# The weighted output bias of an expert mix on GpSimd instead of TensorE, and the sums of two layers in rings

**Trace summary.** One profiled execution on the slowest core, in us unless ns is written; L12 is line 12 of the kernel. 1 busy time (PEld: TensorE's weight loads), 2 busy tenths in 40 slices (PEclk: granted clock), 3 DMA queues, 4 the chain that ended last, 5 costly groups with the idle time before them and its releaser, 6 DMA issues. The chain is left out here.

```text
span 11494.1 us, 109402 instructions
## 1 busy us (share of the span) xinstructions
PE 7345.7 (64%) x22835; PEld 4340.7 (38%) x22835; DVE 5828.7 (51%) x16847; ACT 3436.9 (30%) x7448; POOL 5202.9 (45%) x5326
## 2 busy tenths in 40 slices
PE   1445555555558999997874555555555458777764
PEld 1322222222225556554552222222222345555544
DVE  8945655556565333342244666666666732222234
ACT  1222333323233333332242233333332432222223
POOL 0156666665651000103226556565555555555542
PEclk9766676666669999998986676666766668888987
DMA  3155555555551000002045555555555522222227
GB/s 100 57 172 169 173 169 172 170 169 174 167 174 48 22 22 23 26 26 21 17 94 164 164 170 170 168 172 168 170 165 166 155 76 52 50 52 51 52 77 241
DMA packets 664954, 1336.38 MB, mean 116 GB/s; under 512 B 202515, under 2 KB 401278, under 8 KB 664034
## 3 DMA queue, kind: packets, MB, share of 16 engines
q0 software_dynamic: 238688, 579.40, 20.6%
q1 hardware_dynamic: 399488, 729.67, 17.8%
q10 hardware_dynamic: 26626, 25.65, 0.6%
HBM read 710.23 MB, written 636.81 MB: 117 GB/s over the span
## 5 line engine op out<-in xcount | busy, mean ns | idle before, releaser
L1353 PE MATMUL g1sm_sump<-g_acc,g1sm_to 128*128 128x264 f32 x3520 | 1502.6, 539 | 1309.8 <-DMA f_x<-x 671.7
L1353 PE MATMUL g0sm_sump<-g_acc,g0sm_to 128*128 128x260 f32 x3520 | 1476.4, 531 | 1278.0 <-remote 669.2
L1245 POOL DMA_INDIRECT g_acc<-htab,g1sm_src x1760 | 1736.8, 987 | 1185.1 <-PE g1sm_sump L1353 649.1
L1245 POOL DMA_INDIRECT g_acc<-htab,g0sm_src x1760 | 1725.1, 980 | 1145.4 <-issue 504.1
L1498 DVE TENSOR_TENSOR g_acc<-g_acc 128x256 f32<-128x256 f32 x3520 | 1439.2, 409 | 192.2 <-ACT g_acc L1283 162.2
L1353 PEld LDWEIGHTS g1sm_sump<-g_acc,g1sm_to 128*128 128x128 f32 x3520 | 714.2, 244 | 2045.6 <-issue 1109.8
L1353 PEld LDWEIGHTS g0sm_sump<-g_acc,g0sm_to 128*128 128x128 f32 x3520 | 712.5, 244 | 1982.0 <-issue 1473.4
L801 POOL DMA_INDIRECT re_rerows<-rtab,re_resrc x1024 | 984.0, 961 | 793.6 <-PE f_yp L2569 443.0
L1520 DVE SCALAR_TENSOR_TENSOR g_acc<-g_acc,g0sm_side,g0sm_sump 128x260 f32<-128x260 f32 x1705 | 814.1, 477 | 623.8 <-remote 468.4
L2381 DVE SCALAR_TENSOR_TENSOR g_acc<-f_yp,f_wgt,g_acc 128x256 f32<-128x256 f32 (+1 forms) x784 | 342.8, 479 | 1383.7 <-PE f_yp L2296 1177.6
L1520 DVE SCALAR_TENSOR_TENSOR g_acc<-g_acc,g1sm_side,g1sm_sump 128x264 f32<-128x264 f32 x1705 | 820.6, 481 | 368.1 <-DMA f_x<-x 256.6
(11 more groups left out here) (458 smaller groups left out, 9211.9 us busy)
## 6 DMA issues: line engine op xcount, KB each, us to landing
sums<-g_acc SPq DMA_DIRECT2D x440, 528.0 KB
sums<-g_acc SPq DMA_DIRECT2D x440, 520.0 KB
z<-k_arena SPq DMA_DIRECT2D x96, 512.0 KB
k_arena<-z SPq DMA_DIRECT2D x33, 1024.0 KB
g_acc<-htab,g0sm_src POOLq DMA_INDIRECT x1760
g_acc<-htab,g1sm_src POOLq DMA_INDIRECT x1760
x<-g_acc POOLq DMA_DIRECT2D x48, 512.0 KB, 3.4
re_rerows<-rtab,re_resrc POOLq DMA_INDIRECT x1024
```

The costliest lines, as they stand in the source:

```text
L1245: nc.gpsimd.indirect_dma_start(slot[a][:, u, :], None, table, bass.IndirectOffsetOnAxis(ap=src[a][:, u:u + 1], axis=0)).then_inc(landed[a] ...
L1353: nc.tensor.matmul(sump[u % BANKS][:, 0:W], to[u // LOT % RING][:, u % LOT, :], slot[a][:, u, 0:W], start=True, stop=True).then_inc(summed, 1)
```

**Timings so far.**

| | us |
|---|---|
| median of 3 runs | 11503.01 |
| lowest, highest | 11486.31, 11505.74 |
| the profiled execution | 11495.89 |
| span of its profile | 11494.1 |
| TensorE busy | 7345.7 (64%) |
| VectorE busy | 5828.7 (51%) |
| GpSimd busy | 5202.9 (45%) |
| ScalarE busy | 3436.9 (30%) |

**Computes.**

```python
def _L0_ffn_ref(x, Wr, br, W1, b1, g1, be1, m1, v1, W2, b2, g2, be2, m2, v2, Wo, bo):
    feat = jnp.mean(x, axis=0)
    w = jax.nn.softmax(feat @ Wr + br, axis=-1)
    h = jnp.einsum('bfd,edh->bfeh', x, W1) + b1
    h = jax.nn.relu(_bn(h, g1, be1, m1, v1))
    h = jnp.einsum('bfeh,ehk->bfek', h, W2) + b2
    h = jax.nn.relu(_bn(h, g2, be2, m2, v2))
    y = jnp.einsum('bfeh,ehd->bfed', h, Wo) + bo
    return jnp.einsum('bfed,fe->bfd', y, w)
...
x = x + _L0_gnn_ref(_layernorm(x, axis=-1), edge_index, ...)
x = x + _L0_ffn_ref(_layernorm(x, axis=-1)[None], ...)[0]
```

**Modification.** The bias term is formed by GpSimd, in 8 multiplications and 7 additions over the chunk, and added to the chunk's rows just before the store. `bo` is loaded to all 128 partitions (before: to 8). VectorE waits with the gate weights of a chunk until GpSimd has used those of the chunk before. `acc` holds 4 chunks in the first layer and 24 blocks in the second, used as rings; gathers wait for a free place. VectorE's loop over chunks 19 and 20 is unrolled. The message stages get a buffer of their own where they had used `acc`.

```diff
+HELD = 4
+RING = 24
...
-            self.nc.gpsimd.indirect_dma_start(self.acc[:, b, :], None, self.rows,
+            self.nc.gpsimd.indirect_dma_start(self.acc[:, b % self.acc.shape[1], :], None, self.rows,
...
+                        if n + AHEAD >= RING // 2:
+                            pool.wait_ge(divided, n + AHEAD - RING // 2 + 1)
                         sums.fetch(pool, 2)
...
+                def weigh(i, J=CHUNK):
+                    before = i * (2 * NE - 1)
+                    total = offs[:, 0:J, :]
+                    for e in range(NE):
+                        to = term[e % 2][:, 0:J, :] if e else total
+                        if e == 0:
+                            pool.wait_ge(wgt_ready, i + 1)
+                        nc.gpsimd.tensor_tensor(to, bos[:, e, :].unsqueeze(1).to_broadcast([P, J, DIM]),
+                                                wgt[:, 0:J, e:e + 1].to_broadcast([P, J, DIM]), ALU.mult)\
+                            .then_inc(offs_step, 1)
+                        if e:
+                            pool.wait_ge(offs_step, before + 2 * e)
+                            nc.gpsimd.tensor_tensor(total, total, to, ALU.add).then_inc(offs_step, 1)
+                    pool.wait_ge(offs_step, before + 2 * NE - 1)
+                    pool.sem_inc(offs_ready, 1)
+
                 def store(i, J=CHUNK):
+                    weigh(i, J)
                     pool.wait_ge(ysum_ready, i + 1)
-                    rows = acc[:, bass.ds(i * CHUNK, J), 0:DIM]
+                    rows = part(i, J)
+                    nc.gpsimd.tensor_tensor(rows, rows, offs[:, 0:J, :], ALU.add).then_inc(raised, 1)
+                    pool.wait_ge(raised, i * 2 + 1)
                     pool.dma_start(ov[:, bass.ds(i * CHUNK, J), :], rows).then_inc(stored, 16)
...
+                def follow(i):
+                    if i + AHEAD < NCH:
+                        if i > 0:
+                            pool.wait_ge(lifted_out, 16 * i)
+                        sums.fetch_now(pool, CHUNK if i + AHEAD < NCH - 1 else LAST)
...
                 for half in range(2):
                     order.fetch_seps(pool, half)
                     store(order.chunks + 1 + half)
+                    follow(order.chunks + 1 + half)
                 store(order.chunks + 3)
+                follow(order.chunks + 3)
...
                     layer(h1p, w1s, 0, xT, h1_ready, J)
-                    pe.wait_ge(wgt_ready, i + 1)
-                    for j in range(J):
-                        mm = nc.tensor.transpose(tp[1][0:NE, j, :], wgt[:, j, :], K["ident"][:, :])
-                    mm.then_inc(wT_ready, 1)
-                    pe.wait_ge(wT_copied, i + 1)
-                    for j in range(J):
-                        if j % 2 == 0:
-                            free(0, j // 2)
-                        mm = nc.tensor.matmul(yp[j // 2][:, j % 2, :], wT[:, j, :], bos[:, :], start=True, stop=True)
-                        if j % 2:
-                            mm.then_inc(y_ready, 1)
+                    pe.wait_ge(scores_ready, i + 1)
                     for e in range(NE):
...
                     dve.wait_ge(logits_ready, i + 1)
+                    if not isinstance(i, int) or i > 0:
+                        dve.wait_ge(offs_ready, i)
...
                     dve.sem_inc(wgt_ready, 1)
-                    dve.wait_ge(wT_ready, i + 1)
-                    nc.vector.tensor_copy(wT[:, 0:J, :], tp[1][0:NE, 0:J, :]).then_inc(wT_copied, 1)
-                    for q in range(Q):
-                        dve.wait_ge(y_ready, i * YPC + q + 1)
-                        two = rows(2 * q, 2)
-                        nc.vector.tensor_tensor(two, two, yp[q][:, :, :], ALU.add).then_inc(y_used, 1)
...
-                with loop(dve, at + 1, at + 3) as i:
+                for i in range(at + 1, at + 3):
                     step(i, CHUNK, CHUNK, True)
...
-            acc = g.sb("acc", [P, NB, DIM + heads[0]])
...
+            acc = g.sb("acc", [P, HELD * CHUNK, DIM + heads[0]])
...
-            acc = g.sb("acc", [P, NB, DIM + heads[1]])
...
+            acc = g.sb("acc", [P, RING, DIM + heads[1]])
```

More of the change, by code:

```diff
@@ L1151, in _, with sum_messages @@
                 link(tt(lasts, rank[:, :], quadi[:, 0:1].to_broadcast([P, NB]), ALU.bitwise_or))
-def sum_messages(nc, K, name, tiles, H, table, lay, sums, room, beside):
+def sum_messages(nc, K, name, tiles, H, table, lay, sums, beside):
     W, R, D, G, T = DIM + H, DIM + 2 * H, DIM // H, H // 4, SPAN
@@ L1162, in sum_messages @@
     WC, AC = slice(DIM, DIM + H), slice(DIM, DIM + 2 * H)
-    HELD = 4
     assert tiles % T == 0 and N % 2 == 1 and H % 4 == 0 and T % BANKS == 0 and LOTS % RING == 0 and LOTS % HELD == 0
     with Ctx(nc, name) as c:
+        room = c.sb("room", [P, 2 * T * R + HELD * LOT * W])
         slot = [room[:, a * T * R:(a + 1) * T * R].rearrange("p (t r) -> p t r", r=R) for a in range(2)]
@@ L1821, in finish_and_route @@
     assert NB % 2 == 0 and TW == C
+    held = lambda n: acc[:, 2 * n % RING:2 * n % RING + 2, :]
     with Ctx(nc, name) as c:
@@ L1973, in invert @@
                     sums.landed(dve, n, 2)
-                    nc.vector.reciprocal(rden[:, 2 * n:2 * n + 2, :], acc[:, 2 * n:2 * n + 2, DIM:DIM + H])\
+                    nc.vector.reciprocal(rden[:, 2 * n:2 * n + 2, :], held(n)[:, :, DIM:DIM + H])\
                         .then_inc(inverted, 1)
@@ L1980, in divide @@
                         dve.wait_ge(normed, n - R + 1)
-                    tt(heads(t[n % R][:, :, :]), heads(acc[:, 2 * n:2 * n + 2, 0:DIM]),
+                    tt(heads(t[n % R][:, :, :]), heads(held(n)[:, :, 0:DIM]),
                        rden[:, 2 * n:2 * n + 2, :].unsqueeze(3).to_broadcast([P, 2, H, D]), ALU.mult)\
@@ L2074, in mixing_weights @@
     big = [arena[:, q * size:(q + 1) * size] for q in range(3)]
-    w = {"wrs": c.sb(f"{name}wrs", [P, KC, NE]), "brs": c.sb(f"{name}brs", [P, NE]), "bos": c.sb(f"{name}bos", [NE, DIM]),
+    w = {"wrs": c.sb(f"{name}wrs", [P, KC, NE]), "brs": c.sb(f"{name}brs", [P, NE]), "bos": c.sb(f"{name}bos", [P, NE, DIM]),
          "par": c.sb(f"{name}par", [P, 2, 5, NE * KC]), "w_in": c.sem(f"{name}w_in"), "big_in": [c.sem(f"{name}big_in{q}") for q in range(3)],
@@ L2079, in mixing_weights @@
     loads = [(w["wrs"][:, :, :], wr.rearrange("(k p) e -> p k e", p=P)), (w["brs"][:, :], br.partition_broadcast(P)),
-             (w["bos"][:, :], bo)]
+             (w["bos"][:, :, :].rearrange("p e d -> p (e d)"), bo.rearrange("e d -> (e d)").partition_broadcast(P))]
     for l, arrays in enumerate(((b1,) + bn1, (b2,) + bn2)):
@@ L2094, in mixing_weights, with mix_experts @@
     return w, issue
-def mix_experts(nc, K, name, acc, H, bias, xin, xout, beta, lifted, w, order, spare, sums):
+def mix_experts(nc, K, name, acc, H, bias, xin, xout, beta, lifted, w, order, sums):
     wrs, brs, bos, w_in = w["wrs"], w["brs"], w["bos"], w["w_in"]
@@ L2107, in mix_experts @@
     NT = CHUNK * P
-    YPC = 2 * NE + 2
-    LINKS, XLINKS, AHEAD = 6, 6, 2
+    YPC = 2 * NE
+    LINKS, XLINKS, AHEAD = 6, 6, HELD - 1
+    part = lambda i, J: acc[:, i % HELD * CHUNK:i % HELD * CHUNK + J, 0:DIM]
+    dens = lambda i, J: acc[:, i % HELD * CHUNK:i % HELD * CHUNK + J, DIM:DIM + H]
     with Ctx(nc, name) as c:
@@ L2120, in mix_experts @@
         wgt, top, tot = c.sb("wgt", [P, CHUNK, NE]), c.sb("top", [P, CHUNK]), c.sb("tot", [P, CHUNK])
-        wT = spare[0:NE, 0:NT].rearrange("e (j p) -> e j p", p=P)
+        offs = c.sb("offs", [P, CHUNK, DIM])
+        term = [c.sb(f"term{q}", [P, CHUNK, DIM]) for q in range(2)]
         h1p = [c.ps(f"h1p{m}", [P, NT]) for m in range(KC)]
@@ L2126, in mix_experts @@
         (par_ready, root_ready, x_in, var_ready, sd_ready, xn_ready, xT_ready, xT_copied, logits_ready,
-         scores_ready, exp_ready, wgt_ready, wT_ready, wT_copied, h1_ready, h1_done, h2_ready, h2_done, y_ready,
+         scores_ready, exp_ready, wgt_ready, offs_step, offs_ready, h1_ready, h1_done, h2_ready, h2_done, y_ready,
          y_used, x_used, ysum_ready, stored, passed, ch, normalised, bias_in, raised,
@@ L2130, in mix_experts @@
              "par_ready", "root_ready", "x_in", "var_ready", "sd_ready", "xn_ready", "xT_ready", "xT_copied",
-             "logits_ready", "scores_ready", "exp_ready", "wgt_ready", "wT_ready", "wT_copied", "h1_ready", "h1_done",
+             "logits_ready", "scores_ready", "exp_ready", "wgt_ready", "offs_step", "offs_ready", "h1_ready", "h1_done",
              "h2_ready", "h2_done", "y_ready", "y_used", "x_used", "ysum_ready", "stored", "passed",
@@ L2165, in store @@
                         .then_inc(raised, 1)
-                    pool.wait_ge(raised, i + 1)
+                    pool.wait_ge(raised, i * 2 + 2)
                     pool.dma_start(lv[:, bass.ds(i * CHUNK, J), :], rows).then_inc(lifted_out, 16)
+                def follow(i):
[3 more added lines that the diff above has]
```

(52 more changed lines are left out.)

**Outcome.** Run time went up by 1.5%.

The kernel became slower: 11682.13 us median of 8 runs (11671.06 to 11706.83) against 11508.33 us for the kernel before in the same comparison, a ratio of 1.0154 (95% interval 1.0142 to 1.0167). The profiled execution took 11677.88 us.

A forecast was written before the change was run, and what follows sets the result against it. TensorE was taken to set the pace in the expert mix. From 11503 us, 55 us were subtracted for the earlier second layer and 2 us added for the GpSimd add at the end: 11450 us, between 11418 and 11485.

The forecast's parts named there:

- TensorE's second layer would start 2.2 us earlier in each chunk: Expert mix: without the bias work in TensorE's order, the second layer starts near 4418.8, not 4421.00; 55 us over 25 chunks.
- GpSimd's operations take about 2.3 us and fit into the chunk: Expert mix: 15 GpSimd operations of 128x1024 per chunk at 2.335 us, about 35 us, should just fit even beside gathers.
- The 118 us of work counted for such a chunk: GpSimd's load in four chunks with 49 gathers: operations about 35 us, gathers 63, store and fetch about 20; chunk lasts 134.
- The rings cost nothing: Rings of sums: no cost expected, since GpSimd is already behind VectorE where it now waits.
- VectorE has slack, and is not slowed beside GpSimd: Expert mix: VectorE has slack; its copy beside GpSimd's add was not stretched, 0.68 us; its shorter work gains nothing.
- The way to a slower kernel, near 11690 us: GpSimd's operations take 4.7 us beside VectorE; loaded chunks overrun 26 us each, others about 7; chance of slower 0.13.
- its largest overrun: In the slower case, the four chunks where GpSimd also issues 49 gathers overrun by 26 us each.

**Why the prediction was wrong.**

It forecast 11450 us, faster by about 0.5%; the kernel took 11682 us, 1.5% slower than before. The main cause is that GpSimd's 15 operations per chunk stretch VectorE's, and TensorE then waits for VectorE and ScalarE: the scaling of the normalised rows went from 0.41 to 2.08 us in the mean, additions of 128x1024 from 1.23 to as much as 3.08 us, sorting exchanges beside GpSimd from 0.69 to 2.20 us. With these operations and GpSimd's add at the store left out, and everything else of the change kept, the kernel took 11420.7 us, 0.8% faster than before; with the 15 operations kept and the bias back on TensorE it took 11745.7 us, 2.0% slower.

- **TensorE's second layer would start 2.2 us earlier in each chunk.** Right, it starts 2.33 us earlier, and the step was even too small: in the kernel before a stretch at a granted clock near 0.5 followed the bias matmuls in 10 of 18 chunks; without them it went as well, and the kernel without GpSimd's operations gained 2.9 us per chunk.
- **GpSimd's operations take about 2.3 us and fit into the chunk.** Right: 2.32 and 2.61 us in the mean, 1.9 and 2.35 us where VectorE was quiet. In the chunk after a burst of gathers they were done 18 us before they were needed. (The 118 us of work counted for such a chunk leave out the add at the store, 2.3 us; with it they are 120, still under the 134 us that the chunk has.) Whether they fit was the wrong question, though.
- **The rings cost nothing.** Borne out: they are in the kernel that took 11420.7 us.
- **VectorE has slack, and is not slowed beside GpSimd.** This step failed. The sum had no term for it; between the kernel after (ratio to before 1.0154) and the one without GpSimd's operations (0.9923) lie 2.3%, about 260 us. The evidence was a VectorE copy of 0.68 us, from 4418.27, that ran unchanged beside GpSimd's add of 2.33 us, from 4417.32. That copy reads PSUM, and copies from PSUM were never stretched; the operations at stake read two SBUF tensors, or read and write SBUF. One operation spoke for all, and it was of the kind that is immune.
- **Slack in the mean was taken for slack in time.** VectorE was busy for 20 to 40% of the stage. But in the first expert's slot it must empty a result, normalise the next chunk in 8 us and be ready for the next result, about 10 us after the first. When the normalisation took 19.9 us, as in the chunk looked at, ScalarE's queue stood behind it and the result banks came free late: 197 us of TensorE idle in chunks 1 to 18 against 17.
- **The way to a slower kernel, near 11690 us, had GpSimd's operations taking twice as long.** The time is close by chance: GpSimd's operations grew little, the chunks with bursts, where it put its largest overrun, lost nothing, and VectorE was the engine whose delay reached TensorE.

What decides is which operands meet. With GpSimd's arithmetic replaced by fills, which write SBUF and read nothing, all VectorE operations with two SBUF operands were back at 0.69 and 1.23 us, and only the scaling was stretched, to 2.53 us in the mean; that kernel took 11484.6 us, level with the kernel before beside it (11485.3). With the arithmetic kept but begun after the normalisation, it took 11496.9 us, level with the kernel before as well (11502.8 beside it).

The Trainium skill's page "SBUF — State Buffer", section "Who interferes with whom", states that a VectorE instruction with two SBUF inputs contends with a GpSimd instruction that reads SBUF and not with one that only writes, that `tensor_scalar`, when its operands meet certain conditions, can run in a 2-port mode which contends with GpSimd, and that VectorE with at most one SBUF input outside such modes does not contend. By that rule, the traces agree: exchanges 2.20 us beside arithmetic and 0.69 us beside fills, the scaling above 2 us in the mean beside both, and 0.414 us for statistics that read one SBUF tensor. In which mode the scaling ran no row says; that it is stretched beside fills fits a 2-port mode.

How much of the 2.3% belongs to GpSimd's reads alone is not settled: the fills lasted 27 us in the chunk looked at and the arithmetic 37, and the kernels without the bias term also lack GpSimd's add at the store.

**What to carry to other kernels.**

Before moving elementwise work to an idle GpSimd, list what VectorE does at the same time and where its operands lie: operations with two SBUF operands, and `tensor_scalar` from SBUF to SBUF, were stretched beside GpSimd's arithmetic here, those that read PSUM were not. An observed overlap is evidence only for operations with the same kind of operands. If the work must go there, begin it after the part of VectorE's work that other engines wait for; here that one wait was worth 1.6%.

**What the runs showed of the hardware that was not expected.**

- Beside GpSimd's arithmetic VectorE and GpSimd took turns by whole operations: four scalings of 0.41 us, issued together, took 7.6 to 8.3 us, about one GpSimd operation (1.9 to 2.35 us) each. Beside fills of 1.83 us they mostly did so too, 6.1 to 7.8 us, but in six chunks one scaling of 0.41 us waited 17.5 to 18.8 us, until the last fill was done. What tells the two cases apart was not examined. GpSimd's additions of 2.35 us were stretched too when both had long ones, up to 3.2 us beside VectorE's additions of 128x1024 and 4.0 us beside its operations of 128x1792.
- Waits of a few us were enough to bring the clock of TensorE down: in the kernel after, behind waits of 3.66 and 7.25 us, it ran at a granted clock of 0.67 for 5.2 us and 0.51 for 3.5 us.
- While GpSimd issued bursts of 49 gathers a full chunk took 128 to 139 us in place of 86 to 108 in every one of these kernels. What stops the engines there was not examined.
